# A perceiver block with 64 routed experts: slot arithmetic, the first quads and the closing order rearranged

**Profiler page.** One profiled execution on the slowest core, in us unless ns is written; L12 is line 12 of the kernel. 1 busy time (PEld: TensorE's weight loads), 2 busy tenths in 40 slices (PEclk: granted clock), 3 DMA queues, 4 the chain that ended last, 5 costly groups with the idle time before them and its releaser, 6 DMA issues.

```text
span 448.1 us, 11228 instructions
## 1 busy us (share of the span) xinstructions
PE 404.4 (90%) x4287; PEld 344.2 (77%) x4287; DVE 286.0 (64%) x804; ACT 152.7 (34%) x291; POOL 186.1 (42%) x245
## 2 busy tenths in 40 slices
PE   4999999999999999999999999999658999997933
PEld 3867788879879789799798798888557888885722
DVE  1266455679778778778688697486774755545117
ACT  2124335344353453453453452533022223221100
POOL 4921020030470460550641632807531777777700
PEclk9999999999999999999999999999969999999969
DMA  8942990000100100103600175618184999991065
GB/s 257 345 111 110 393 393 27 23 4 23 49 3 26 47 0 23 47 0 119 232 0 0 47 205 162 243 10 320 47 236 141 358 378 380 376 368 30 2 253 215
DMA packets 45394, 67.27 MB, mean 150 GB/s; under 512 B 7993, under 2 KB 39881, under 8 KB 44336
## 3 DMA queue, kind: packets, MB, share of 16 engines
q1 hardware_dynamic: 32512, 51.59, 33.6%
q0 software_dynamic: 5632, 8.43, 5.4%
q10 hardware_dynamic: 7216, 6.79, 4.9%
HBM read 48.63 MB, written 22.07 MB: 158 GB/s over the span
## 4 chain that ended last, share of the span: by engine, by line
PE 51%; POOL 18%; issue 15%; DMA 7%; DVE 4%; ACT 2%; ACTq 1%; POOLq 1%; SPq 0%; DVEq 0%
PE ps L1204 10%; POOL token_results L648 8%; PE ps L1348 6%; PE ps L1326 6%; PE ps L1365 5%; POOL row_of_slot L629 3%; PE ps L1300 3%; PE ps L1290 3%; POOL expert_tokens L620 3%; PE ps L1427 3%; PE ps L1381 2%; PE ps L1533 2%; DMA row_of_slot<-row_now,slot_now 2%; PE ps L1405 2%; DMA seg_i<-in_seg_dram 2%
## 5 line engine op out<-in xcount | busy, mean ns | idle before, releaser
L587 POOL TENSOR_TENSOR rstd<-rstd,half_neg 128x1 f32<-128x1 f32 x8 | 4.5, 558 | 123.9 <-DVE rstd L695 123.9
L648 POOL DMA_INDIRECT token_results<-is_all,row_u x32 | 31.5, 983 | 25.1 <-DVE is_all L995 15.9
L629 POOL DMA_INDIRECT row_of_slot<-row_now,slot_now x32 | 32.6, 1020 | 8.6 <-issue 8.3
L1472 PE MATMUL ps<-xT,big 128*128 128x256 f32 x128 | 30.9, 394 | 1.7 <-DVE OT L995 1.7
L1096 ACT ACTIVATE pool_b<-pool_b 128x1024 f32<-128x1024 f32 x16 | 16.9, 1057 | 43.5 <-DVE pool_b L764 43.5
L1326 PE MATMUL ps<-early,queries 64*64 64x128 f32 x1024 | 31.6, 272 | 0.0
L620 POOL DMA_INDIRECT expert_tokens<-rn,slot_now x28 | 28.3, 1009 | 7.6 <-issue 7.6
L761 DVE TENSOR_REDUCE x_max<-ps 128x8 f32<-128x1024 f32 x16 | 19.5, 1218 | 18.5 <-PE ps L1326 18.5
L1326 PEld LDWEIGHTS ps<-early,queries 64*64 64x64 f32 x1024 | 27.8, 133 | 3.6 <-issue 3.6
L1348 PEld LDWEIGHTS ps<-kv_nat,xpT 128*128 128x128 f32 x256 | 29.2, 192 | 1.5 <-issue 1.5
L1348 PE MATMUL ps<-kv_nat,xpT 128*128 128x65 f32 x256 | 30.1, 276 | 0.1
(11 more groups left out here) (271 smaller groups left out, 986.1 us busy)
## 6 DMA issues: line engine op xcount, KB each, us to landing
expert_tokens<-big SPq DMA_DIRECT2D x8, 1024.0 KB, 11.0
big<-in_experts_dram SPq DMA_DIRECT2D x2, 1536.0 KB
xpT<-expert_tokens ACTq DMA_DIRECT2D x6, 512.0 KB
big<-in_experts_dram SPq DMA_DIRECT2D x16, 192.0 KB
early<-in_ctx_dram SPq DMA_DIRECT2D x8, 256.0 KB, 2.9
big<-in_w_o_dram SPq DMA_DIRECT2D x1, 2048.0 KB
early<-in_experts_dram SPq DMA_DIRECT2D x1, 1536.0 KB
queries<-in_experts_dram SPq DMA_DIRECT2D x1, 1536.0 KB
```

Source lines behind the costliest of these rows:

```text
L629: g.indirect_dma_start(out=row_table, out_offset=bass.IndirectOffsetOnAxis(ap=slot_now[:, j:j + 1], axis=0), in_=row_now[:, j:j + 1], in_o ...
L648: g.indirect_dma_start(out=y_rows, out_offset=bass.IndirectOffsetOnAxis(ap=row_u[:, u:u + 1], axis=0), in_=y_blk[k][:, j * D:(j + 1) * D], ...
L1472: last = m.matmul(bank(2 * part + k)[:, 2 * P * n:2 * P * n + 2 * P], w[:, k, c, P * n:P * n + P], xT[:, c, 2 * v:2 * v + 2, :], start=(c ...
```

**Timings so far.**

| | before |
|---|---|
| median of 3 runs | 451.2 us (448.23 to 451.95) |
| profiled execution, its own time | 449.9 us |
| span of the profile | 448.1 us, mean granted clock 0.98 |
| busy: PE, DVE, ACT, POOL | 404.4, 286.0, 152.7, 186.1 us |
| share of the chain that ended last | PE 51%, POOL 18%, issue 15%, DMA 7%, DVE 4% |
| result scatters (L648) | 64, in 345.07 to 427.1 us |

**Computes.**

```python
x = x + xattn(layernorm(x), ctx, seg_id)     # 16 heads over 128 latent keys, a band of 9 keys per query
x = x + attn(layernorm(x))                   # 16 causal heads of 16
x = x + ffn(layernorm(x))

def ffn(x):                                  # n = 1024 tokens, d = 256, E = 64 experts, F = 64, K = 4
    logits = flat @ router_w
    scores = softmax(logits)
    _, topk_idx = top_k(logits + router_bias, K)
    topk_scores = take_along_axis(scores, topk_idx)
    topk_scores = topk_scores / topk_scores.sum(-1, keepdims=True)
    comb = zeros((n, E)).at[arange(n)[:, None], topk_idx].set(topk_scores)
    g = silu(einsum('nd,edf->nef', flat, wg))
    u = einsum('nd,edf->nef', flat, wu)
    routed = einsum('ne,nef,efd->nd', comb, g * u, wd)
    shared = einsum('nsh,shd->nd', silu(flat @ swg) * (flat @ swu), swd)   # 2 shared experts of 256
    return routed + shared
```

**Modification.**

- In the tail, the steps stand in another order.
- The slot arithmetic of a tile takes 8 waves ahead of the slots instead of 11. What only later tiles need (tokens counted, blocks taken, room, last block) moves behind the slots. The counts of blocks lie in one array shifted by one column rather than two.
- The last tile writes its slots to a buffer of its own, slot_last, without waiting for the row scatters of the tile before; its own row scatters wait for those instead.
- SyncE loads the tokens of quads 0 and 1, then the row table, then quads 2 and 3, instead of all four and then the row table.
- The down products of quad 0 and the copy of their results come right behind quad 0, ahead of the up products of quad 1 and ahead of turning the row table; those of quads 1 to 15 stay where they were.
- At the end the loads of results come in the order of tiles 0, 1, 6, 2, 7, 3, 5, 4, and are added in the order 0, 1, 2, 6, 3, 7, 4, 5; both orders were 0, 6, 1, 7, 2, 3, 5, 4.

```diff
--- before.py
+++ after.py
@@ -81,19 +81,20 @@
          ("s", 0), ("x", 9.5), ("a", 3), ("s", 1), ("x", 10), ("c", 2), ("x", 11), ("b", 4), ("s", 2), ("a", 4),
          ("x", 12.5), ("b", 5), ("s", 3), ("a", 4.5), ("b", 6), ("a", 4.6), ("x", 12), ("x", 14), ("b", 6.5),
          ("x", 13), ("x", 15), ("a", 4.7), ("b", 7), ("a", 5), ("x", 16), ("b", 7.5), ("b", 9), ("x", 17), ("a", 6)]
-TAIL_ORDER = [("y", 18, 7), ("b", 1, 6), ("a", 0, 7), ("u", 0), ("a", 0.5, 7), ("c", 1, 5), ("b", 2, 6), ("a", 1, 7),
-              ("a", 2, 7), ("g", 0), ("f", 0), ("h", 0), ("b", 3, 6), ("g", 1), ("a", 3, 7), ("a", 4.5, 7),
-              ("a", 4.6, 7), ("a", 4, 7), ("b", 4, 6), ("u", 1), ("b", 5, 6), ("b", 6, 6), ("a", 4.7, 7),
-              ("b", 6.5, 6), ("u", 2), ("f", 1), ("a", 5, 7), ("b", 7, 6), ("g", 2), ("f", 2), ("b", 7.5, 6),
-              ("h", 1), ("c", 2, 5), ("h", 2), ("a", 6, 7), ("d", 0), ("b", 1, 7), ("b", 9, 6), ("b", 2, 7),
-              ("b", 3, 7), ("u", 3), ("g", 3), ("r", 0), ("c", 1, 6), ("b", 4, 7), ("g", 4), ("b", 5, 7), ("f", 3),
-              ("d", 1), ("h", 3), ("b", 6, 7), ("b", 6.5, 7), ("g", 5), ("b", 7, 7), ("c", 2, 6), ("d", 2), ("u", 4),
-              ("f", 4), ("f", 5), ("r", 1), ("b", 7.5, 7), ("r", 2), ("u", 5), ("b", 9, 7), ("d", 3), ("h", 4),
-              ("h", 5), ("d", 4), ("r", 3), ("w", 0), ("r", 4), ("d", 5), ("ids", 0), ("eid", 0), ("r", 5), ("w", 1)]
+TAIL_ORDER = [("y", 18, 7), ("b", 1, 6), ("a", 0, 7), ("u", 0), ("c", 1, 5), ("a", 0.5, 7), ("b", 2, 6), ("a", 1, 7),
+              ("a", 2, 7), ("g", 0), ("g", 1), ("f", 0), ("f", 1), ("a", 3, 7), ("h", 0), ("a", 4, 7), ("b", 3, 6),
+              ("b", 4, 6), ("g", 2), ("b", 5, 6), ("a", 4.7, 7), ("u", 1), ("a", 4.5, 7), ("a", 4.6, 7), ("a", 5, 7),
+              ("b", 6, 6), ("b", 6.5, 6), ("b", 7, 6), ("b", 7.5, 6), ("c", 2, 5), ("f", 2), ("h", 1), ("a", 6, 7),
+              ("u", 2), ("b", 1, 7), ("d", 0), ("b", 9, 6), ("h", 2), ("b", 2, 7), ("g", 3), ("u", 3), ("b", 3, 7),
+              ("b", 4, 7), ("d", 1), ("f", 3), ("b", 5, 7), ("r", 0), ("r", 1), ("g", 4), ("f", 4), ("h", 3),
+              ("b", 6, 7), ("u", 4), ("c", 1, 6), ("b", 6.5, 7), ("b", 7, 7), ("u", 5), ("b", 7.5, 7), ("d", 2),
+              ("b", 9, 7), ("g", 5), ("r", 2), ("d", 3), ("f", 5), ("w", 0), ("h", 4), ("h", 5), ("d", 4), ("r", 3),
+              ("ids", 0), ("r", 4), ("eid", 0), ("d", 5), ("r", 5), ("c", 2, 6), ("w", 1)]
 E_PRE = 6
 
 PE_TILES = (6, 7, 5)
-RES_ORDER = (0, 6, 1, 7, 2, 3, 5, 4)
+LOAD_ORDER = (0, 1, 6, 2, 7, 3, 5, 4)
+RES_ORDER = (0, 1, 2, 6, 3, 7, 4, 5)
 PICKS = 12
 WAVES = 12
 
@@ -221,6 +222,7 @@
         row_u = sb("row_u", [P, NBLK * CAP // P], U32)
         gate_j = sb("gate_j", [P, TOPK, NT])
         slot_now = sb("slot_now", [P, TOPK], U32)
+        slot_last = sb("slot_last", [P, TOPK], U32)
 
 
         taken = sb("taken", [P, 3 * E + 2])
@@ -228,8 +230,8 @@
         blocks_all = taken[:, 3 * E:3 * E + 1]
         eid_col = taken[:, 3 * E + 1:3 * E + 2]
         wk = sb("wk", [P, 8, E])
-        ids_all, old_all = (big[:, 3 * GW + 2 * WQ + NT * E * n:3 * GW + 2 * WQ + NT * E * (n + 1)].rearrange(
-            "p (t e) -> p t e", t=NT) for n in range(2))
+
+        ids_all = big[:, 3 * GW + 2 * WQ:3 * GW + 2 * WQ + NT * (E + 1)].rearrange("p (t e) -> p t e", t=NT)
         chosen_now = sb("chosen_now", [P, E], BF16)
         block_1 = sb("block_1", [P, 1])
         eid_i = sb("eid_i", [1, P], I32)
@@ -348,6 +350,10 @@
 
         def is_last(t):
             return isinstance(t, int) and t == NT - 1
+
+        def slots_of(t):
+
+            return slot_last if is_last(t) else slot_now
 
         def normed(t):
 
@@ -474,10 +480,12 @@
             load_own(4)
             load_own(5)
             sp.wait_ge(scattered, 16 * TOPK * NT)
-            for g in range(QBUF):
-                load_tokens(sp, g)
+            load_tokens(sp, 0)
+            load_tokens(sp, 1)
             sp.wait_ge(row_set, 16 * TOPK * NT)
             sp.dma_start(row_of[:, :], row_units).then_inc(ld_r, 16)
+            load_tokens(sp, 2)
+            load_tokens(sp, 3)
             sp.wait_ge(eid_ready, 1)
             for g in range(NQ):
                 if g + WBUF < NQ:
@@ -486,7 +494,7 @@
             for k in range(QBUF):
                 sp.wait_ge(st_y[k], 16 * QB * (NQ // QBUF))
             done(sp, "q_xT_pe", NQ - 1)
-            for t in RES_ORDER:
+            for t in LOAD_ORDER:
                 sp.dma_start(res_blk[t], y_rows[P * TOPK * t:P * TOPK * (t + 1), :].rearrange("(p j) d -> p (j d)", j=TOPK)).then_inc(
                     ld_res(t)[0], 16)
             for t in RES_ORDER:
@@ -612,22 +620,24 @@
 
             def r_scatter(t):
                 pool.wait_ge(zero_done, 16 * ZEROS + 16)
-                pool.wait_ge(S["r_slot"], WAVES * t + WAVES)
+                pool.wait_ge(S["r_slot"], WAVES * t + 9)
 
                 n = int(is_last(t))
                 g.tensor_tensor(held_p[:, n:n + 1], half_neg[:, :], half_neg[:, :], ALU.mult)
                 for j in range(TOPK):
                     g.indirect_dma_start(
-                        out=xs, out_offset=bass.IndirectOffsetOnAxis(ap=slot_now[:, j:j + 1], axis=0),
+                        out=xs, out_offset=bass.IndirectOffsetOnAxis(ap=slots_of(t)[:, j:j + 1], axis=0),
                         in_=normed(t), in_offset=None).then_inc(scattered, 16)
 
             def r_rows(t):
+                if is_last(t):
+                    pool.wait_ge(row_set, 16 * TOPK * t)
                 g.tensor_scalar(row_now[:, :], row_now[:, :], float(P * TOPK), None, ALU.add).then_inc(zeroed, 1)
                 pool.wait_ge(zeroed, t + 13)
                 g.tensor_tensor(held_p[:, 2:3], half_neg[:, :], half_neg[:, :], ALU.mult)
                 for j in range(TOPK):
                     g.indirect_dma_start(
-                        out=row_table, out_offset=bass.IndirectOffsetOnAxis(ap=slot_now[:, j:j + 1], axis=0),
+                        out=row_table, out_offset=bass.IndirectOffsetOnAxis(ap=slots_of(t)[:, j:j + 1], axis=0),
                         in_=row_now[:, j:j + 1], in_offset=None).then_inc(row_set, 16)
 
             run_tiles(pool, {
@@ -858,8 +868,9 @@
                 dve.wait_ge(ld_r, 32)
                 dve.wait_ge(su_ev, SETUP)
                 logits_t = bank(7)[:, D:D + E]
+                v.tensor_tensor(biased[:, :], logits_t, rb_sb[:, :], ALU.add).then_inc(S["r_pick"], 1)
                 v.tensor_copy(logit[:, t, :], logits_t).then_inc(S["r_pick"], 1)
-                step(6, v.tensor_tensor(biased[:, :], logits_t, rb_sb[:, :], ALU.add))
+                dve.wait_ge(S["r_pick"], PICKS * t + 5)
                 v.memset(held[:, :], 0.0)
                 step(7, v.max(top_v[:, :], biased[:, :]))
                 v.memset(held[:, :], 0.0)
@@ -883,7 +894,8 @@
                 def wave(n, *ins):
                     ins[-1].then_inc(S["r_slot"], 1)
                     dve.wait_ge(S["r_slot"], WAVES * t + n)
-                cnt, rank, more, new, ids, diff, over, slot = (wk[:, n, :] for n in range(8))
+                cnt, rank, more, new, over, slot, own, diff = (wk[:, n, :] for n in range(8))
+                old, ids = ids_all[:, t, 0:E], ids_all[:, t, 1:E + 1]
                 local, add = (bank(6)[:, E * n:E * n + E] for n in range(2))
                 if part == 0:
                     done(dve, "r_rank_pe", t)
@@ -894,32 +906,36 @@
 
                     wave(2, v.tensor_tensor(more, cnt, room_of, ALU.is_gt),
                          v.scalar_tensor_tensor(new, cnt, float(-CAP), room_of, ALU.add, ALU.is_gt),
-                         v.tensor_copy(tokens_of, cnt),
                          v.tensor_tensor(over, rank, room_of, ALU.is_ge),
                          v.tensor_tensor(slot, rank, last_of, ALU.add))
                     wave(3, v.tensor_tensor(new, new, more, ALU.add),
-                         v.tensor_tensor(slot, slot, room_of, ALU.subtract))
-                    wave(4, v.scalar_tensor_tensor(room_of, new, float(CAP), room_of, ALU.mult, ALU.add))
+                         v.tensor_tensor(slot, slot, room_of, ALU.subtract),
+                         v.tensor_tensor(own, last_of, over, ALU.mult))
                     return
 
+
                 v.memset(held[:, :], 0.0)
-                wave(5, v.tensor_tensor_scan(ids, ones_f[:, 0:E], new, blocks_all, ALU.mult, ALU.add))
-                wave(6, v.tensor_copy(blocks_all, ids[:, E - 1:E]),
-                     v.tensor_copy(ids_all[:, t, :], ids),
-                     v.tensor_tensor(old_all[:, t, :], ids, new, ALU.subtract),
-                     v.scalar_tensor_tensor(diff, ids, float(CAP), last_of, ALU.mult, ALU.subtract))
-                wave(7, v.scalar_tensor_tensor(new, new, float(-CAP), diff, ALU.mult, ALU.add),
-                     v.tensor_tensor(more, more, diff, ALU.mult))
-                wave(8, v.tensor_tensor(over, new, over, ALU.mult),
```

(31 more changed lines are left out.)

**Estimate beforehand.** The prediction took GpSimd's 64 result scatters to bound the kernel from 345.07 us on. It subtracted 4.8 us for their earlier start and 2.0 us for the close from 451.2, giving 444.4 us, range 440.0 to 448.5.

**Effect.** Faster: a run takes 0.72% less time than it did.

| | before | after |
|---|---|---|
| median, 14 runs each | 449.6 us (448.23 to 451.95) | 446.6 us (444.33 to 447.88) |
| ratio | | 0.9928, 95% interval 0.9911 to 0.9945 |
| profiled execution, its own time | 449.9 us | 446.2 us |
| span of the profile | 448.1 us | 444.5 us |
| first result scatter | 345.07 us | 338.84 us |

The kernel is 0.72% faster, about 3.2 us. The median before is now that of 14 runs; of the first three it was 451.2 us. Gains given in us are the ratio times the median before; the two medians themselves are 3.0 us apart.

What follows compares the result with a forecast made beforehand.

Steps and rivals of the forecast that it cites:

- faster by over 1%: Outcome case for the whole kernel's time, given 0.74; within 1% had 0.22 and slower by over 1% had 0.04.
- GpSimd issues 64 result scatters without a stop, and the end follows its start.: Result scatters: 0.98 us each, 0.30 between, from 345.07 to 427.1 us; the end moves with the moment they can start.
- The last tile's scatters begin 2.7 us earlier.: Last tile's token scatters: slot_last and three waves fewer let them begin some 2.7 us earlier.
- The row table arrives near 336 us instead of 338.6, and all behind it shifts by the same 2.7 us.: Row table's turn, before at 338.63 us: arrives near 336, perhaps 335; everything from it on shifts by 2.7 us.
- The first result scatter is issued near 338 us.: Quad 0's down products and copy end near 337 us instead of 344.28; first scatter near 338, 7 us earlier.
- Quad 1's results follow at 345.2 us: Quad 1's copy ends near 345.2 us; GpSimd waits 2 us, scatters end near 422.3; 4.8 us gained.
- The close gains 2 us.: Closing sums: VectorE adds tiles 1 and 2 during its 3.11 us idle wait for tile 6; 2 us counted.
- The loop and the tail order count nothing.: Loop keeps its number of VectorE operations, counted as nothing; new tail order taken as neutral, within 2 us either way.

**Why the direction was right and the gain forecast was twice the measured one.**

444.4 us were forecast, a gain of 6.8 us (1.5%) counted from a median of 451.2; measured were 446.6 us and a gain of 3.2 us (0.72%), 0.9928 with an interval of 0.9911 to 0.9945. The time lies in the stated range of 440.0 to 448.5, but "faster by over 1%", which had been given 0.74, did not come about. Part of the nearness is luck of the base: the 451.2 was a median of three runs, 1.6 us above the 449.6 of fourteen. From 449.6 the same terms give 442.8 us, 3.8 below the measured time and not 2.2.

The main cause of the gain, by runs that took one part out: the last tile's slots no longer wait for the row scatters of the tile before (with the shared buffer put back the kernel took 448.8 us, ratio 0.9977, 2.2 us lost), and VectorE adds tiles 1 and 2 while TensorE sums tile 6 (with the old closing order 448.2 us, ratio 0.9965, 1.7 us lost). Those two, put alone on the kernel before, gave 0.9953, 2.1 us. The parts don't add up: 2.2 and 1.7 are more than the 3.2 of the whole, and more than the 2.1 of the two alone. The slots' own buffer was taken out of a kernel with the shorter slot arithmetic and put into one without it, where the slots themselves come 1.7 us later (315.12 against 313.39 us), so the two numbers don't price the same thing. The most visible part, quad 0's down products ahead of quad 1's up products, gave nothing: alone it gave 0.9995 (0.9967 to 1.0024), and the change without it took 446.0 us (0.9911).

Step by step:

- *GpSimd issues 64 result scatters without a stop, and the end follows its start.* The pace held: the last 60 scatters, from 347.19 to 424.26 us, took 77.1 us, 76.8 were forecast. "Without a stop" did not.
- *The last tile's scatters begin 2.7 us earlier.* They began 3.39 us earlier (317.74 to 314.35), 0.34 of it because the slot arithmetic itself began earlier (310.12 to 309.78). Right.
- *The row table arrives near 336 us instead of 338.6, and all behind it shifts by the same 2.7 us.* It arrived near 332, 6.6 us earlier, and set nothing. The path had changed: now the load of quad 0's tokens and quad 0 itself came last. Of the 3.39 us that the token scatters gained, 2.43 were left when TensorE turned the tokens (328.35 to 325.92 us), as that load took 5.11 us instead of 4.22, and 2.14 when it turned the row table (338.63 to 336.49).
- *The first result scatter is issued near 338 us.* It was issued at 338.84.
- *Quad 1's results follow at 345.2 us, since a block of down products of 1.10 us falls out ahead of them; GpSimd waits 2 us for them; 4.8 us are gained.* This is the step that failed. The results were copied at 346.42 and the fifth scatter came at 347.19, so GpSimd stood idle for 3.40 us, and the scatters ended 2.86 us earlier than before in that profile and 2.18 in a second one of the same kernel. Of the 1.8 us between the 345.4 forecast for the fifth scatter and 347.19, 0.5 is the later turn of the row table; 0.7 is that the down products had cost only 0.41 us where they stood: from the start of one quad's up products to the next's it takes 4.68 us with them and 4.27 without, 0.41 less and not 1.10, because TensorE then waits for ScalarE's copy of the next quad's turned tokens, which the up products read (the copy ends at 340.86 us, and TensorE, idle for 0.44 us, begins quad 2's up products at 340.96; the profile names no releaser for this wait, the kernel's order of waits does); and 0.6 is the way from the end of a copy to GpSimd's DMA, 0.77 us where 0.2 was counted, although the trace of the kernel before had it: a copy ended at 344.28 and its scatter began at 345.07.
- *The close gains 2 us.* 1.7 by the times, 1.5 by the time from the last scatter's end to the end of the span, in eight profiles. Nearly right; the first two profiles alone said 0.74.
- *The loop and the tail order count nothing.* In the profile the last tile's slot arithmetic began 0.34 us earlier. No run separates these two from the rest, and the 1.2 us between the whole change and its two main parts alone may hide here.

Why the early down products didn't pay here: they stay early for quad 0 only. Quad 0's results come sooner, those of quad 1 still come behind quad 2's up products, so their distance grows from 4.67 to 8.56 us, and GpSimd has about 5.2 us of work in between. What the start gains, 3.0 us, the gap of 3.1 us takes back. With the down products back behind quad 1's up products the first scatter came 3.03 us later and the last at the same time, 424.25 against 424.26 us.

The terms measured by time don't quite add up with the profiles: 3.2 us less 1.7 for the close leaves 1.5 us for the start, against 2.2 and 2.9 in the two profiles. Two profiles of one kernel differ by 0.7 us at either end, which covers most of it; the rest stays open.

**What to carry to other kernels.**

When the last engine of a pipeline paces everything, giving it its first item sooner helps only if the second item comes within the time that it spends on the first: look at the distance of the first two results, not at the first alone. Work that fills another wait (here the down products, while ScalarE copied the next quad's tokens out of PSUM) costs less than its own duration, and gives back less when it is moved away. A buffer shared by two tiles can put a DMA's landing time on the critical path; a second buffer of 2 KB (128 x 4 numbers) was worth 2.2 us here, where the move of the down products was worth nothing.

**What the runs showed of the hardware.**

TensorE's clock in the first quad differs between runs of nearly the same work. Busy times and granted clock by stretch (the columns are PE, PEld, DVE, ACT and POOL busy time with counts, then the granted clock, the DMA share and GB/s), for the whole change:

```profile
322.00:325.80 3.80, 0.53 (x3) 0.13 (x1) 3.09 (x6) 0.00 (x0) 2.30 (x3) 1.00 0.85 253
325.80:328.00 2.20, 1.95 (x8) 1.58 (x8) 2.10 (x4) 0.09 (x1) 0.00 (x0) 0.55 0.11 35
329.00:331.00 2.00, 1.93 (x18) 1.96 (x20) 1.93 (x3) 1.23 (x1) 0.00 (x0) 0.50 0.80 252
333.00:336.00 3.00, 2.11 (x32) 1.68 (x34) 1.38 (x2) 1.18 (x2) 0.00 (x0) 1.00 0.70 197
```

and for the same kernel with the old closing order, which is the same up to there:

```profile
322.00:325.80 3.80, 1.08 (x6) 0.60 (x4) 2.58 (x5) 0.00 (x0) 2.85 (x3) 1.00 0.86 220
325.80:328.00 2.20, 1.20 (x8) 1.04 (x8) 2.09 (x4) 0.47 (x1) 0.00 (x0) 0.98 0.36 105
329.00:331.00 2.00, 2.00 (x22) 2.00 (x20) 1.90 (x4) 0.84 (x1) 0.00 (x0) 0.50 0.83 262
333.00:336.00 3.00, 2.11 (x40) 1.55 (x41) 1.02 (x3) 1.01 (x1) 0.00 (x0) 1.00 1.00 328
```

TensorE had little to do from 322 to 325.8 us in both. In the first it turned quad 0's tokens at 0.55 of full speed, near the 1.2 GHz level (1.95 us for 8 matmuls), in the second at 0.98, near 2.4 GHz (1.20 us), and its up products took 3.68 and 3.23 us against 1.97 in later quads. In the second the clock was back sooner as well: from 331 to 332 us it was 0.84 against 0.50, from 332 to 333 us 1.00 against 0.57. From the start of the tokens' turn to the row table's it took 10.57 us in the first and 9.37 in the second, 1.2 us that no change of the program made. The second began that stretch 0.37 us later, and the 0.83 us that are left stand at the first result scatter (338.84 and 338.01 us) and at the end of the last (424.26 and 423.43). The Trainium skill, page "TensorE: Matmul & The Clock Gate", section "What's actually happening", says that the slow clock is the resting state and that activity releases the fast one. The trace agrees: after the stretch with little to do the granted clock was 0.50 in quad 0's up products, and 1.00 from 333 us on.

The load of quad 0's tokens (512 KB) took 4.1 to 4.5 us from its issue to TensorE's turn in the three profiles of kernels that issue four such loads in a row (4.22, 4.46, 4.06), and 4.9 to 5.7 us in the five profiles of those that issue two and then wait for the row table (5.11, 5.14, 5.27, 4.92, 5.67). The loads in a row were not the slower ones. The cause was not tested, and it is worth 0.9 us of the 3.4 that the earlier token scatters gained.
